# DeepFM scoring kernel: two late embedding chunks fetched wholly row by row, squares moved to VectorE, bias rows added outside TensorE

## What was changed

- All four fields of chunk 11 in tiles 2 and 3 (512 rows) are fetched row by row: 314 rows by SyncE, 198 by ScalarE, which begins in tile 0. GpSimd makes 100 gathers instead of 101.
- From tile 1, group 1 on VectorE makes the sums of squares instead of ScalarE.
- For tiles 0 to 2 the biases of layers 2 and 3 are added by VectorE from a buffer, and the ReLU of layer 2 moves behind the transposition. Six bias matmuls of TensorE go.
- The numeric loads and splits of tile 0 come some chunks later, two transpositions of tile 0 (chunks 3 and 5) come after the chunk's low products, ScalarE makes the high part of chunk 0 in tiles 2 and 3, and the second half of hidden 1 is turned in the middle of the first step of tiles 2 and 3.

The diff, cut to its core:

```diff
+BIAS_SLOT = 2
-LATE = [(2, 2 * LATE_CHUNK + 1), (2, 2 * LATE_CHUNK), (3, 2 * LATE_CHUNK + 1)]
+LATE = [(2, 2 * LATE_CHUNK + 1), (2, 2 * LATE_CHUNK), (3, 2 * LATE_CHUNK + 1), (3, 2 * LATE_CHUNK)]
-SP_SHARE = [P, 80, 96]
+SP_SHARE = [P, 100, 86, 0]
-ACT_CHUNKS = CHUNKS + 4
+SLOW_ROWS = [3, 5]
+ACT_HIGH = [(n // CHUNKS, n % CHUNKS) for n in range(CHUNKS + 4)]
+ACT_HIGH += [(t, 0) for t in range(2, TILES)] + [(LAST, CHUNKS - 2), (LAST, CHUNKS - 1)]
+FIRST_ROWS = [2, 1, 4, 1, 4, 2, 2, 2, 1, 1, 1, 1, 2]
+ACT_ROWS = len(LATE) * P - SP_ROWS
...
+        biases = raw[:, BIAS_SLOT, 0:H2 + H3]
+        biased3 = raw[:, (BIAS_SLOT + 1) % RING, 0:H3]
...  GpSimd
                 for c in range(CHUNKS):
-                    late = is_late(t, c)
-                    if t > 0 and not late:
+                    if is_late(t, c):
+                        continue
+                    if t > 0:
                         pool.wait_ge(xt_done, (t - 1) * CHUNKS + c + 1)
...  ScalarE
-            def hidden2_relu(t):
-                act.wait_ge(l2_done, t + 1)
-                act.activation(h2, acc2[:, :], ACT.Relu).then_inc(relu2, 1)
-
             def hidden2_high(t):
                 act.wait_ge(h2t_done, t + 1)
-                act.activation(h2t_hi[:, :, :], ht_ps[0][:, :], ACT.Copy).then_inc(h2hi_done, 1)
+                act.activation(h2t_hi[:, :, :], ht_ps[0][:, :], ACT.Relu).then_inc(h2hi_done, 1)
...
             high_part(1)
+            act.wait_ge(late_ready, 1)
+            first = numbers_by_act(0, 32)
             for c in range(CHUNKS):
                 x_high(0, c)
                 weight(c + RING)
                 if c + 2 <= W1_ITEMS + 1:
                     high_part(c + 2)
-                if c == 1:
+                rows_by_act(first, FIRST_ROWS[c])
+                if c == 4:
                     act.wait_ge(num_zeroed, 1)
                     numeric_stacks(0, 1)
-                if c == 2:
+                if c == 5:
                     numeric_stacks(1, 3)
...
             hidden1_relu(2)
+            x_high(3, 0)
             hidden1_high(2, 0)
+            rows_by_act(numbers, 1)
             hidden1_high(2, 1)
-            rows_by_act(numbers, 3)
-            squares(3, 0)
-            hidden2_relu(2)
+            rows_by_act(numbers, 27)
             hidden2_high(2)
-            rows_by_act(numbers, 5)
-            squares(3, 1)
-            rows_by_act(numbers, 5)
-            squares(3, 2)
-            rows_by_act(numbers, 5)
-            squares(3, 3)
-            squares(3, 4)
+            numbers = numbers_by_act(160, 19)
+            rows_by_act(numbers, 19)
+            numbers = numbers_by_act(179, ACT_ROWS - 179)
+            rows_by_act(numbers, ACT_ROWS - 179)
             x_high(3, 11)
-            squares(3, 5)
             x_high(3, 12)
-            squares(3, 6)
...  VectorE
             def sums(t, j):
...
+                if t * GROUPS + j > GROUPS:
+                    if j == 0:
+                        dve.wait_ge(fm_done, t - 1)
+                    dve.wait_ge(squared, t * GROUPS + j)
+                    rows_ = embeddings(t, j)
+                    dve.scalar_tensor_tensor(junk_sq[:, 0:rows_.shape[1] * P].rearrange("p (c k) -> p c k", k=P),
+                                             rows_, 1.0, rows_, ALU.mult, ALU.mult,
+                                             accum_out=sq_sum[:, t % 2, j:j + 1]).then_inc(squared, 1)
...
+            def hidden2_bias(t):
+                dve.wait_ge(l2_done, t + 1)
+                dve.wait_ge(biases_in, 16)
+                dve.tensor_tensor(h2, acc2[:, :], biases[:, 0:H2], ALU.add).then_inc(relu2, 1)
...
             def deep_sum(t):
                 dve.wait_ge(l3_done, t + 1)
-                dve.scalar_tensor_tensor(junk_h3[:, :], acc3[:, 0:H3], 0.0, consts[:, 0:H3],
+                h3 = acc3[:, 0:H3]
+                if t < LAST:
+                    dve.tensor_tensor(biased3, h3, biases[:, H2:H2 + H3], ALU.add).then_inc(bias3_added, 1)
+                    dve.wait_ge(bias3_added, t + 1)
+                    h3 = biased3
+                dve.scalar_tensor_tensor(junk_h3[:, :], h3, 0.0, consts[:, 0:H3],
...  TensorE
-                        pe.matmul(acc2[:, :], pick, num_r[:, 0:H2], start=True, stop=False)
...
-            def layer3_bias(t):
...
-                pe.matmul(acc3[:, 0:H3], pick, num_r[:, H2:H2 + H3], start=True, stop=False)
...
             for c in range(CHUNKS - 1):
                 twin(c + 1)
-                step(0, c)
-                if c == 9:
+                if c + 1 in SLOW_ROWS:
+                    layer1_a(0, c)
+                    layer1_b(0, c)
+                    turn_rows(0, c + 1)
+                else:
+                    step(0, c)
+                if c == CHUNKS - 2:
                     pe.wait_ge(num_lo_made, 3)
                     pe.wait_ge(squares_made, 2)
-                if c >= 9:
-                    numeric_terms(c - 9)
-                if c == 10:
                     layer1_numeric(0)
+                    numeric_terms(0)
...
             for t in range(2, TILES):
                 turn_rows(t, 0)
-                turn_hidden1(t - 1)
-                first_step(t)
+                turn_hidden1(t - 1, 0)
+                first_step(t, partial(turn_hidden1, t - 1, 1))
```

More of the change, by code:

```diff
@@ L1 @@
 from contextlib import ExitStack
+from functools import partial
 import concourse.bass as bass
@@ L56 @@
 LATE_ROWS += [(i, p) for i, n in enumerate(SP_SHARE) for p in range(n, P)]
-ACT_CHUNKS = CHUNKS + 4
+SLOW_ROWS = [3, 5]
+ACT_HIGH = [(n // CHUNKS, n % CHUNKS) for n in range(CHUNKS + 4)]
+ACT_HIGH += [(t, 0) for t in range(2, TILES)] + [(LAST, CHUNKS - 2), (LAST, CHUNKS - 1)]
+DVE_HIGH = [(t, c) for t in range(TILES) for c in range(CHUNKS) if (t, c) not in ACT_HIGH]
+FIRST_ROWS = [2, 1, 4, 1, 4, 2, 2, 2, 1, 1, 1, 1, 2]
+ACT_ROWS = len(LATE) * P - SP_ROWS
 LATE_FIELDS = [2 * LATE_CHUNK, 2 * LATE_CHUNK + 1]
@@ L63, in chunks_of, with deepfm_kernel @@
     return 2 * j, min(2 * j + 2, CHUNKS)
-def deepfm_kernel(nc, x_cat, late_cat, table, late_tables, numeric, row_consts, weights, out):
+def deepfm_kernel(nc, x_cat, late_cat, table, late_tables, numeric, row_consts, bias_rows, weights, out):
     with ExitStack() as ctx:
@@ L78, in deepfm_kernel @@
         field_base = sb("field_base", [P, TILES, FIELDS], I32)
-        rows = sb("rows", [P, TILES, FIELDS], I32)
+        rows = field_base
         g = sb("g", [P, CHUNKS + len(LATE_TILES), 2 * ROW])
@@ L125, in deepfm_kernel @@
         late_wrap = sums_flat[0:1, 0:len(LATE_ROWS)]
-        wrap = sums_flat[:, GROUPS * ROW:GROUPS * ROW + TILES * FIELDS]
+        wrap = sums_flat[:, 2 * GROUPS * ROW - TILES * FIELDS:2 * GROUPS * ROW]
         acc1 = [ps(f"acc1_{i}", [P, HALF]) for i in range(2)]
@@ L141, in deepfm_kernel @@
         late_in = [sem(f"late_in{i}") for i in range(len(LATE))]
-        late_pool_in = sem("late_pool_in")
         num_in = sem("num_in")
         consts_in = sem("consts_in")
+        biases_in = sem("biases_in")
         raw_in = [sem(f"raw_in{i}") for i in range(RING)]
@@ L185, in deepfm_kernel @@
         acc3_free = sem("acc3_free")
+        bias3_added = sem("bias3_added")
         deep_done = sem("deep_done")
@@ L218, in linear @@
             return g[:, slots_of(t, j), 0:2 * ROW:2 * ROW - 1]
[L220 to L225, removed]
         def x_high_made(eng, t, c):
[L228 to L232, removed]
+            if (t, c) in ACT_HIGH:
+                eng.wait_ge(xhi_act, ACT_HIGH.index((t, c)) + 1)
             else:
-                eng.wait_ge(xhi_dve, n - ACT_CHUNKS + 1)
+                eng.wait_ge(xhi_dve, DVE_HIGH.index((t, c)) + 1)
         def chunk_landed(eng, t, c):
@@ L240, in chunk_landed @@
                         eng.wait_ge(late_in[i], 16 * P)
-                if t == LAST:
-                    eng.wait_ge(late_pool_in, 16)
             else:
@@ L308, in _ @@
                     for a in range(2):
-                        if late and (t, 2 * c + a) in LATE:
-                            continue
                         pool.indirect_dma_start(
@@ L313, in _ @@
                             bass.IndirectOffsetOnAxis(rows[:, t, 2 * c + a:2 * c + a + 1], 0))\
-                            .then_inc(late_pool_in if late else rows_in[c], 16)
+                            .then_inc(rows_in[c], 16)
         @block.scalar
@@ L376, in hidden1_high, with numbers_by_act, rows_by_act @@
                    .then_inc(h1hi_done, 1)
-            def hidden2_relu(t):
-                act.wait_ge(l2_done, t + 1)
-                act.activation(h2, acc2[:, :], ACT.Relu).then_inc(relu2, 1)
             def hidden2_high(t):
                 act.wait_ge(h2t_done, t + 1)
-                act.activation(h2t_hi[:, :, :], ht_ps[0][:, :], ACT.Copy).then_inc(h2hi_done, 1)
+                act.activation(h2t_hi[:, :, :], ht_ps[0][:, :], ACT.Relu).then_inc(h2hi_done, 1)
+            def numbers_by_act(n0, count):
```

(133 more changed lines are left out.)

## What the kernel has to compute

```python
lin = bias + x_num @ w_num + lin_cat[fid, x_cat].sum(axis=1)
vn = x_num[:, :, None] * v_num[None, :, :]
vc = v_cat[fid, x_cat]
v = jnp.concatenate([vn, vc], axis=1)
sum_v = v.sum(axis=1)
interactions = 0.5 * (sum_v * sum_v - (v * v).sum(axis=1)).sum(axis=1, keepdims=True)
deep_in = jnp.concatenate([x_num, vc.reshape(vc.shape[0], -1)], axis=1)   # 13 + 26*64
h = jax.nn.relu(deep_in @ W1 + b1)      # 1024
h = jax.nn.relu(h @ W2 + b2)            # 512
h = jax.nn.relu(h @ W3 + b3)            # 256
deep_out = h @ Wo + bo
return lin + interactions + deep_out
```

## Where the time went without the edit

| | |
|---|---|
| time, median of 3 runs | 150.4 us (149.76 to 150.68) |
| the profiled execution's own time | 149.69 us |
| its span in the trace | 147.9 us |
| busy: TensorE matmul | 133.4 us (90%) |
| busy: GpSimd | 96.8 us (65%) |
| busy: VectorE | 87.4 us (59%) |
| busy: ScalarE | 54.1 us (37%) |
| granted TensorE clock | 1.00 in every stretch of 10 us |

### One profiled run, no edit

One profiled execution on the slowest core, in us unless ns is written; L12 is line 12 of the kernel. 1 busy time (PEld: TensorE's weight loads), 2 busy tenths in 40 slices (PEclk: granted clock), 3 DMA queues, 4 the chain that ended last, 5 costly groups with the idle time before them and its releaser, 6 DMA issues.

```text
span 147.9 us, 2840 instructions
## 1 busy us (share of the span) xinstructions
PE 133.4 (90%) x647; PEld 103.2 (70%) x647; DVE 87.4 (59%) x254; ACT 54.1 (37%) x129; POOL 96.8 (65%) x108
## 2 busy tenths in 40 slices
PE   0049887999999999999999999999999999999994
PEld 0027665756877578878778878778787887686982
DVE  2534884999589696147567326665563276534723
ACT  4227454968768831042133022212420321115130
POOL 2777777777777777777777777777777777710000
PEclk9999999999999999999999999999999999999999
DMA  3967789989887543243234334332234442310000
GB/s 79 348 199 161 182 234 299 260 237 291 237 234 177 109 28 32 28 28 31 29 27 32 27 29 28 32 27 33 23 31 28 28 32 28 28 15 4 0 0 2
DMA packets 7403, 13.60 MB, mean 92 GB/s; under 512 B 3285, under 2 KB 3418, under 8 KB 7386
## 3 DMA queue, kind: packets, MB, share of 16 engines
q0 software_dynamic: 3232, 3.37, 24.8%
q10 hardware_dynamic: 2416, 7.82, 16.5%
q1 hardware_dynamic: 1738, 2.23, 4.8%
HBM read 13.41 MB, written 0.00 MB: 91 GB/s over the span
## 4 chain that ended last, share of the span: by engine, by line
PE 71%; DMA 16%; DVE 3%; issue 3%; POOL 3%; ACT 2%; ACTq 0%
PE acc L806 12%; PE acc L813 11%; PE acc L816 11%; DMA raw<-in_weights 8%; DMA g<-in_table,rows 7%; PE acc L879 4%; PE acc L875 4%; PE acc L876 4%; PE xt_ps L784 3%; POOL g L311 3%; PE ht_ps L866 2%; PE acc L897 2%; DVE w_lo L541 2%; PE acc L836 1%; PE acc L898 1%
## 5 line engine op out<-in xcount | busy, mean ns | idle before, releaser
L311 POOL DMA_INDIRECT g<-in_table,rows x101 | 95.9, 950 | 32.3 <-issue 28.1
L813 PE MATMUL acc<-w_lo,x_hi 128*128 128x512 f32 x90 | 32.5, 442 | 0.0
L806 PE MATMUL acc<-w_hi,x_hi 128*128 128x512 f32 x90 | 29.5, 410 | 0.3 <-ACT x_hi L344 0.2
L816 PE MATMUL acc<-w_hi,x_lo 128*128 128x512 f32 x90 | 28.7, 401 | 0.0
L571 DVE CAST x_hi<-xt_ps 128x128 fp32r<-128x128 f32 x33 | 9.5, 288 | 26.7 <-PE xt_ps L784 26.7
L332 ACT ACTIVATE w_hi<-raw 128x1024 fp32r<-128x1024 f32 x18 | 19.1, 1059 | 10.7 <-DMA raw<-in_weights 9.1
L354 ACT ACTIVATE junk_sq<-g 128x256 bf16<-128x256 f32 (+1 forms) x28 | 11.1, 397 | 27.1 <-issue 23.6
L573 DVE TENSOR_TENSOR x_lo<-xt_ps,x_hi 128x128 fp32r<-128x128 f32 x52 | 15.1, 290 | 9.5 <-ACT x_hi L344 8.2
L806 PEld LDWEIGHTS acc<-w_hi,x_hi 128*128 128x128 f32 x90 | 16.4, 193 | 5.7 <-ACT x_hi L344 2.5
L541 DVE TENSOR_TENSOR w_lo<-raw,ht_ps 128x512 fp32r<-128x512 f32 x25 | 16.5, 681 | 6.2 <-PE ht_ps L776 6.2
L816 PEld LDWEIGHTS acc<-w_hi,x_lo 128*128 128x128 f32 x90 | 17.2, 191 | 4.1
(11 more groups left out here) (131 smaller groups left out, 177.5 us busy)
## 6 DMA issues: line engine op xcount, KB each, us to landing
raw<-in_weights ACTq DMA_DIRECT2D x14, 512.0 KB, 5.2
g<-in_late_table SPq DMA_DIRECT2D x304, 0.3 KB
raw<-in_weights SPq DMA_DIRECT2D x4, 512.0 KB, 5.5
g<-in_table,rows POOLq DMA_INDIRECT x101, 3.4
g<-in_late_table ACTq DMA_DIRECT2D x80, 0.3 KB
hidden<-in_numeric ACTq DMA_DIRECT2D x2, 108.1 KB, 6.9
consts<-in_row_consts ACTq DMA_DIRECT2D x1, 129.0 KB, 5.5
hidden<-in_numeric ACTq DMA_DIRECT2D x1, 100.1 KB, 5.6
```

The lines of the kernel that those rows point to most:

```text
L311: pool.indirect_dma_start(g[:, slot_of(t, c), a * ROW:(a + 1) * ROW], None, table, bass.IndirectOffsetOnAxis(rows[:, t, 2 * c + a:2 * c + ...
L806: pe.matmul(acc[:, :], x_hi[:, n % SLOTS, :], w_hi[:, c, w], start=(c == 0), stop=False)
L813: pe.matmul(acc[:, :], x_hi[:, n % SLOTS, :], w_lo[:, c, w], start=False, stop=False)
L816: mm = pe.matmul(acc[:, :], x_lo[:, n % SLOTS, :], w_hi[:, c, w], start=False, stop=False)
```

## Timing with the edit

Slower: a run takes 20.1% more time than it did.

The changed kernel takes 180.94 us (median of 10 runs, 178.87 to 184.57), the kernel before 149.9 us beside it (149.32 to 150.93): a ratio of 1.201, 95% interval 1.196 to 1.207. It is 31 us slower.

The account below looks back on a forecast made before the run. TensorE, busy nearly without a gap from about 50 us, was to bound the kernel; waiting for chunk 11's rows until about 132.2 us eats the gains, ending about 1 us later than before: 151.1 us, range 148.3 to 152.6.

Parts of the forecast that it names:

- the price of the loads: ScalarE, before its last 38 rows: two loads of 19 numbers at 1.35 us each, estimated from 24 and 32 numbers.
- The mechanism that the prediction did name: Chunk 11 of tile 3: late rows hold TensorE's turning until about 132.2 us, where it would want it at 129.4.
- The terms of that sum: ScalarE behind hidden 2 of tile 2: 38 rows 11.7 us, with two loads 14.4 us; last issue ends near 130.5 us.
- The 1.7 us for the landing: Chunk 11 of tile 3: estimated time for the last rows to land after their issue, 1.7 us.
- The gains: Six bias matmuls about 1.06 us, one gather less 1.25 us, tile 0 about 0.5 us.
- 0.5 us in tile 0: Tile 0, where TensorE waited for rows: later numeric loads and two later transpositions may give about 0.5 us.
- The price of 0.4 us for a square: VectorE: added squares estimated at 0.4 us each from similar operations, said to fit into its idle time.
- GpSimd's last gather: End of the gathers: one gather less brings the last, begun at 128.94 us before, forward by 1.25 us.
- SyncE's term: SyncE's late rows: at the old rate from 6.62 us, 314 rows end at 130 to 130.6 us.

## Afterwards

### Why the prediction was wrong

The forecast was 151.1 us (148.3 to 152.6), about 1 us over the kernel before; measured were 180.94 us.

**The main cause was not seen.** Row numbers are loaded into ScalarE's registers from a buffer, and with SyncE's share at 314 rows every load of ScalarE began 4 or 8 bytes past a multiple of 16 bytes, counted from the start of that buffer. Such a load of 32 numbers took 7.1 us, about 0.22 us a number; one that began at a multiple of 16 bytes took 2.2 us. The seven loads together took 43.9 us, and 14.9 us with the numbers placed at multiples of 128 bytes. ScalarE's ReLUs and splits began only behind the loads and row issues ahead of them, in one case after 18.6 us, and TensorE waited. With nothing changed but the places of these numbers the kernel took 157.2 us instead of 180.9: some 23 of the 31 us. In one run with seven places for the seven loads, the two that began 4 and 8 bytes past such a multiple took 7.0 and 7.1 us and the other five 1.9 to 2.3 us. The kernel before shows the same when its numbers are moved by 10 places: its loads went from 1.68, 1.66 and 2.15 us to 5.33, 5.30 and 7.18 us, and the kernel from 149.6 to 153.06 us in one run.

**The step that failed** was the price of the loads: the prediction put two loads of 19 numbers at 1.35 us each, by their count alone, from loads that all began at multiples of 32 bytes, and left the other five out as if ScalarE had room for them. The two took 4.24 and 4.33 us, the five 7.0 to 7.1 us each. The first of these five stood ahead of the first split of tile 0, which came at 13.79 us instead of 11.21, and ScalarE's last row went out at 157.3 us, where 130.5 us was forecast.

**A term was left out: TensorE's clock.** In the changed kernel TensorE waited 3.4, 2.3, 2.1 and 9.2 us for ScalarE's operands and rows, and soon after each of these waits the granted clock was 0.50 to 0.52 for a stretch of 2 to 4.5 us (76 to 78, 90 to 92, 106 to 108 and 158.5 to 163 us), the lower of its two levels (1.2 GHz). TensorE's busy time grew by 8.2 us of the 30.0 us of the span, with six matmuls fewer; the other 21.8 us are idle time.

**The mechanism that the prediction did name was there, and too small.** It said that the last rows of ScalarE would land after TensorE wants chunk 11 of tile 3, the last chunk that is fetched row by row, and that TensorE would stand there until 132.2 us, 2.8 us late. In the changed kernel TensorE stood 9.2 us there. With the loads well placed it still stood 4.5 us, turned the chunk at 137.26 us, and then ran at a granted clock of 0.58 for 4 us, which cost some 1.6 us more. The terms of that sum were off: ScalarE's high part of hidden 2 of tile 2, behind which the last 38 rows stand, came at 119.4 us, not 116; the 38 rows took 0.336 us each (14.71 us less the 1.96 us of the load among them), not 0.31; and the two loads took 1.87 and 1.96 us, not 1.35. So the last issue ended at 136.1 us, not 130.5. The 1.7 us for the landing had no row behind it; the chunk was turned 1.2 us after the last issue had ended. With the row fetches of the kernel before put back (304 rows by SyncE, 80 by ScalarE, one field gathered) and the rest of the change kept, the kernel took 151.5 us, 5.7 us less than the 157.2 us with the loads well placed.

**The gains did not come.** The prediction took 1.06 us for six bias matmuls and 0.5 us in tile 0, where the work on the numeric fields was moved to later chunks, and let VectorE's squares fit into its idle time, without a term for its bias adds. With the row fetches of before, the rest of the change was 1.5% slower than the kernel before in four runs (0.8 to 2.2%); with the numeric loads, splits and squares back at their old chunks too, 0.7% slower (0.4 to 0.9%). In that last kernel TensorE was busy 131.8 us instead of 133.4 us, so the saved matmuls are there, but it was idle 3.2 us longer. It waited 7.2 us for gathered rows instead of 4.4 us, all in tile 0, although the gathers began when they did before (the 31st at 41.46 us, before at 41.49); the last chunk of tile 0 was turned at 41.66 us instead of 41.08. And it waited 1.2 us for splits of VectorE, where it had not waited before. VectorE had the time on average, but not where the work was put: at the end of tile 1 a bias add of 0.42 us and squares of 0.41 us stood ahead of the split of the last chunk, and TensorE waited 0.7 us. The price of 0.4 us for a square was right (0.398 us mean of 20). GpSimd's last gather did begin 1.24 us earlier in the kernel with the loads well placed (127.70 us instead of 128.94), as forecast, but this could not show, since TensorE there waited 4.5 us for ScalarE's rows. TensorE came to chunk 11 of tile 3 at 132.8 us in that kernel, 2.0 us later than in the kernel before, where the forecast had it 1.4 us earlier.

**SyncE's term came close**: 314 rows ended at 131.0 us, where 130 to 130.6 us were forecast, and ScalarE's rows ended later.

What stays open: whether the later numeric work of tile 0 costs anything (with it put back alone, in the kernel with the loads well placed, 158.0 us were measured against 157.2 us, and the latter's runs spread over 3 us), why TensorE waits longer for gathered rows in tile 0, and what the other orders are worth one by one.

The Trainium skill, page "SBUF — State Buffer", section "Operand start alignment", lets a 4-byte operand start at any multiple of 4 bytes, and says that this is about legality and not speed. The traces here agree: ScalarE's loads of 4-byte numbers that began 4 and 8 bytes past a multiple of 128 bytes ran. They took 7.02 and 7.08 us, where one that began 16 bytes past took 2.27 us.

### What to carry to other kernels

When a change moves a split point (314 rows instead of 304), look at every address that is derived from it, not only at the counts: pad the buffer so that each register load begins at a multiple of 16 bytes. An engine whose queue issues many small transfers pays for its loads and issues in its compute as well (a ReLU of ScalarE stood 18.6 us behind them here), so put them where nothing behind them is awaited. Idle time of an engine as a share of the span says little about whether an added operation delays the next operand; read the order of its work between two operands that the busiest engine wants.

### What the runs showed of the hardware

- A register load of ScalarE costs about 0.067 us a number when it begins at a multiple of 16 bytes (32 numbers: 2.15 to 2.27 us) and 0.22 us a number at 4 or 8 bytes past one (19 numbers: 4.24 us, 24: 5.3 us, 32: 7.1 us). The well placed loads of 19 numbers took 1.87 to 1.96 us, more than 19 times 0.067; an estimate of 16 numbers at the low price and 3 at the high one gives 1.07 + 0.66 = 1.73 us. SyncE's load of 26 numbers took 2.10 us, about as long as one of 32 (2.12 us), and its load of 16 in the kernel before 1.29 us. So the numbers over a multiple of four may cost more, which is argued and not shown: no run changed the count alone.
- SyncE's loads of 32 numbers, all at multiples of 128 bytes from the start of the buffer, took 2.1 us in every kernel, also in those where ScalarE's took 7.1 us. Whether SyncE's would be as slow at other places was not tried.
- After 4.5 us in which TensorE had nothing to do, the granted clock was 0.58 over the next 4 us; after 9.2 us it was 0.50 from 158.5 to 163 us, and after 3.4 us, beginning about 2 us behind the wait, 0.50 from 76 to 78 us. Behind a wait of 2.8 us in tile 0 and one of 1.9 us in tile 3 of the changed kernel it stayed at 1.00. At the start of the kernel before TensorE was idle for 7.4 us, and the granted clock stayed at 1.00 in the stretches behind it.
